# Decoder layers on one Trainium2 core: fp32 probabilities and values in the multi-head attentions, another load order, three banks for the last experts, and a new table of times

## The chip, the cores and the metric

The kernel runs on one core of a Trainium2 chip. The metric is the device time of one execution in microseconds (us). Three timed executions of the kernel before took 771.61, 771.83 and 775.64 us; the median is 771.83 us.

## What is computed

The reference is a chain of two decoder layers on `x` of 32 sequences x 64 tokens x 128 features, with a context `ctx_1024` of the same size. Cut to what matters:

```python
# layer 0
x = layernorm(x + self_attention(x))      # 16 heads of 8, causal; beta*softmax + alpha*Id - gamma*mean
x = layernorm(x + cross_attention(x, c))  # 16 heads of 8, context c
x = layernorm(x + ternary_ffn(x))         # quantised x and weights, depthwise conv of 3 taps, 512 hidden
# layer 1
x = layernorm(x + rotary_attention(x))    # one head of 128
x = layernorm(x + cross_attention(x, c))  # 16 heads of 8, context c
h = attention(x)                          # one head of 128, keys only of the own sequence
x = layernorm(x + moe(h))                 # 8 experts, all evaluated, softmax gate, 128 -> 512 -> 128
```

Three of these attentions have 16 heads of 8 features. In each, probabilities `p = softmax(q k')` of 64 x 64 per head and sequence are multiplied by values `v` of 64 x 8.

## The kernel before, in words

**Jobs.** The 2048 tokens are cut into eight jobs of 256 tokens (four sequences). Jobs alternate between two streams `s`, 0 and 1, each with its own PSUM banks `pS`, `pT`, `pG` (scores, transposes, results). A job runs through all of both layers up to `x6`, the input of the experts. The experts of all jobs share the banks `pZ` (gate and hidden units) and `pY` (down products).

**Order.** There is no scheduler at run time. Each engine (PE = TensorE, DVE = VectorE, ACT = ScalarE, POOL = GpSimd, SP = SyncE, which only issues DMAs) has one generator for the setup, one for each job (`job_tensor`, `job_vector`, ...) and one for the experts of each job (`experts_tensor`, ...). A generator yields a nominal time and then issues a few instructions; `in_time` always resumes the one with the lowest time. The times therefore only fix the order of instructions on each engine. What really waits is decided by semaphores. `Job.start` is the start of a job (74.05 apart), `WHEN` holds the places within a job ("keys" is its first work, "mha0" to "mha2" the three 16-head attentions, "x1" the transposes behind the first layer norm, "x6" its last), and they are stretched by 1.35. `UNIT` is the nominal distance of the units of the experts.

**A 16-head attention** takes four steps `i` of 8 heads x 128 tokens. Of each step, PE forms scores in `pS` (`scores`), DVE takes the maximum (`row_max`) and subtracts it (`shift`), ACT takes exp (`exps`), and PE transposes the result into `pT` (`transpose_probs`). ACT then copies `pT` to fp16 (`probs_hi`), and DVE subtracts that copy from `pT` for a second fp16 part (`probs_lo`). PE multiplies (`attend`): for each of 8 pairs of heads and sequences, the high part by a value block of 36 columns (18 of high, 18 of low values, the 9th of each head a one that sums the row), and the low part by the 18 high ones. After every second step ACT copies the products with the low values out (`out_lo`), and DVE adds them to the others (`out_sum`) and multiplies by the reciprocal of the sums (`out_norm`). The values are split in the same way, by `values_hi` on ACT and `values_lo` on DVE, two instructions for each of the three attentions.

**The experts of a job** are 40 units: for each of 8 experts four blocks of 128 hidden units (`up`: three fp16 matmuls into `pZ`, then a ReLU on ACT) and one matmul that spreads the gate. Three units later each block is multiplied by its fp32 down weights (`down`, into `pY`). `up` of a unit waits until ACT has read the one bank of the unit before. After the fourth block DVE scales `pY` by the gate, and POOL adds it to `acc`.

Of the kernel before, what the change touches and what calls it, by code (L numbers as in the profile page):

```python
# [45 lines left out]
LOADS = 5  # L46
# [21 lines left out]
LEAD = 20.0  # L68
CYCLE = 148.1
OFFSET = 74.05  # L70
STRETCH = 1.35
STEP = 2.4
EXPERTS_AFTER = 1.5
GATES = 5.0
UNIT = 1.43
TURN = GATES + (UNITS + LAG) * UNIT + 7.0
WHEN = {"keys": 0.0, "values": -18.6, "spread0": 4.6, "mha0": 6.5, "k2": 17.8, "ln0": 20.1, "x1": 22.0,
# [90 lines left out]
def allocate(nc, ctx):  # L168
# [64 lines left out]
    k.olo = sb("olo", [P, 2, D])  # L233
# [84 lines left out]
    k.loaded = sems("loaded")  # L318
    k.base_a = sems("base_a")
# [11 lines left out]
    k.values_hi = sems("values_hi")  # L331
    k.values_lo = sems("values_lo")
# [37 lines left out]
def shared_buffers(nc, k):  # L370
# [10 lines left out]
    k.hqb = [k.pt[:, s, 0, 0, :].bitcast(BF16) for s in STREAMS]  # L381
    k.hqT = [k.pt[:, s, 0, 1, :].bitcast(BF16).rearrange("p (b m) -> p b m", b=HB) for s in STREAMS]
# [114 lines left out]

def setup_sync(nc, sp, k, ins):

    w1, w2, conv = k.stage[:, 0], k.hh[:, 0, 0:2].rearrange("p b t -> p (b t)"), k.hh[:, 1].rearrange("p b t -> p (b t)")  # L500
    yield 0.5
    sp.dma_start(k.wp[:, EARLY * P:], ins["wp"][:, EARLY * P:]).then_inc(k.w_rest_in, 16)
    yield 13.0
    sp.dma_start(w1, ins["w1c"]).then_inc(k.ternary_in, 16)
    sp.dma_start(w2, ins["w2c"]).then_inc(k.ternary_in, 16)
    yield 15.0
# [13 lines left out]
    for piece in range(PIECES):  # L520
        yield 50.0 + 4.0 * piece
# [21 lines left out]
def setup_scalar(nc, act, k, ins):  # L543

    yield 0.0
    act.dma_start(k.consts[:], ins["consts"]).then_inc(k.consts_in, 16)
    act.dma_start(k.wp[:, 0:EARLY * P], ins["wp"][:, 0:EARLY * P]).then_inc(k.w_in, 16)
# [3 lines left out]
    yield 3.0  # L551
# [5 lines left out]
    yield 4.0  # L557
# [12 lines left out]
    for piece in range(PIECES):  # L570
        yield 56.0 + 4.0 * piece
# [5 lines left out]
def setup_gpsimd(nc, pool, k):  # L577
# [17 lines left out]
    yield 27.0  # L595
# [4 lines left out]
    for tap in range(3):  # L600
        yield 32.0 + 3.0 * tap
# [3 lines left out]
    for piece in range(PIECES):  # L605
        yield 57.0 + 4.0 * piece
# [5 lines left out]
def setup_vector(nc, dve, k):  # L612
# [11 lines left out]
    yield 20.0  # L624
# [3 lines left out]
    yield 23.0  # L628
# [6 lines left out]
    yield 25.0  # L635
# [5 lines left out]
    yield 26.0  # L641
# [8 lines left out]
    yield 35.0  # L650
# [8 lines left out]
    yield 49.0  # L659
# [5 lines left out]
def job_sync(nc, sp, k, J, ins):  # L665
# [53 lines left out]
def job_tensor(nc, pe, k, J):  # L719
# [263 lines left out]
def job_scalar(nc, act, k, J):  # L983
# [62 lines left out]
    def out_lo(m, t):  # L1046
        n = J.times(3 * TS, TS * m + t)
        act.wait_ge(k.attended[s], J.times(3 * STEPS, STEPS * m + 2 * t + 2))
        if n:
            act.wait_ge(k.out_sum[s], 2 * n)  # L1050
# [771 lines left out]
```

## Time and profile before

| | |
|---|---|
| median of three timed executions | 771.83 us |
| the profiled execution | 771.1 us, span of its instructions 769.3 us |
| PE busy | 629.9 us (82%) |
| DVE busy | 529.2 us (69%) |
| ACT busy | 401.0 us (52%) |
| POOL busy | 141.4 us (18%) |

The span is read from the first to the last instruction of the program. A busy time is the union of an engine's records. Records of PE overlap, since matmuls are pipelined: the start of one to the start of the next is what a matmul costs in a row of many. A fp32 matmul leaves two records (a transpose leaves one), so 256 fp32 matmuls stand as x512.

### The profile page before, as it was taken

How to read it: one execution, taken by the hardware profiler on the slowest of the kernel's cores; microseconds unless marked ns; L12 is line 12 of the kernel's file. 1: busy time of each engine (PE TensorE's matmuls, PEld its weight loads, DVE VectorE, ACT ScalarE, POOL GpSimd, SP SyncE). 2: the span in 40 equal slices, each digit the busy share in tenths (PEclk: the TensorE clock that was granted, in tenths of full speed). 3: DMA queues.
4: the chain of work that ended last, by engine and by line, in shares of the span. 5: the costliest groups of instructions: out<-in, count | busy, mean ns of one | idle time of the engine just before them, and what ended most of it. 6: DMA issues, size and time to landing. Idle time of an engine off the chain costs nothing.

```text
span 769.3 us, 14434 instructions
## 1 busy us (share of the span) xinstructions
PE 629.9 (82%) x5234; PEld 417.7 (54%) x5234; DVE 529.2 (69%) x1429; ACT 401.0 (52%) x906; POOL 141.4 (18%) x193
## 2 busy tenths in 40 slices
PE   2545576678999899999998999899989998888685
PEld 2223244445666566657665767576656664555342
DVE  4744576848787888787878787878788777453201
ACT  2324233526665656565665566556656564454242
POOL 6312201010202120211211122112120212111111
PEclk9655678869999999999999999999999999999698
DMA  9234010011001200020003000300030000000000
GB/s 262 69 106 141 29 26 29 1 35 56 29 2 35 62 19 12 16 82 2 29 1 96 2 29 1 96 1 29 3 89 9 29 2 7 1 1 1 8 0 8
DMA packets 35945, 28.01 MB, mean 36 GB/s; under 512 B 3801, under 2 KB 32481, under 8 KB 35874
## 3 DMA queue, kind: packets, MB, share of 16 engines
q1 hardware_dynamic: 35154, 25.65, 11.2%
q10 hardware_dynamic: 720, 1.44, 0.6%
q8 instruction: 42, 0.69, 0.4%
q14 instruction: 29, 0.24, 0.1%
HBM read 19.73 MB, written 7.34 MB: 35 GB/s over the span
## 4 chain that ended last, share of the span: by engine, by line
PE 56%; DVE 19%; ACT 12%; issue 5%; POOL 5%; DMA 1%; SPq 0%; POOLq 0%; ACTq 0%; DVEq 0%
PE pY L1569 12%; PE pS L727 7%; PE pT L802 6%; PE pT L727 5%; PE pG L817 4%; PE pZ L1539 4%; PE pS L791 3%; ACT hh L1625 3%; DVE x L1290 3%; PE pZ L1541 3%; PE pZ L1540 3%; PE pG L727 2%; POOL rstd L1478 2%; DVE pt L1222 2%; PE pG L765 2%
## 5 line engine op out<-in xcount | busy, mean ns | idle before, releaser
L1569 PE MATMUL pY<-hh,w2e 128*128 128x256 f32 x512 | 162.9, 401 | 0.0
L1625 ACT ACTIVATE hh<-pZ,cols 128x256 f32<-128x256 f32 x256 | 121.4, 474 | 75.9 <-PE pZ L1541 75.6
L1720 POOL TENSOR_TENSOR acc<-acc,ym 128x256 f32<-128x256 f32 x64 | 47.2, 737 | 314.9 <-DVE ym L1683 314.9
L1036 ACT CAST pt<-pT 128x512 f16<-128x512 f32 x96 | 56.1, 585 | 64.1 <-PE pT L802 64.1
L1539 PE MATMUL pZ<-x6h,w1e 128*128 128x256 f16 x256 | 72.1, 282 | 19.0 <-ACT hh L1625 15.7
L1569 PEld LDWEIGHTS pY<-hh,w2e 128*128 128x128 f32 x512 | 79.0, 193 | 11.7 <-issue 3.8
L1207 DVE TENSOR_REDUCE mx<-pS 128x8 f32<-128x512 f32 x96 | 66.0, 688 | 24.4 <-PE pS L791 24.1
L1222 DVE TENSOR_TENSOR pt<-pT,pt 128x512 f16<-128x512 f32 x96 | 65.5, 683 | 18.5 <-ACT pt L1036 18.0
L817 PE MATMUL pG<-vb,pt 128*64 128x36 f16 x768 | 54.8, 192 | 20.8 <-DVE pt L1222 13.1
L1541 PE MATMUL pZ<-x6h,w1e 128*128 128x256 f16 x256 | 70.9, 277 | 0.0
L1540 PE MATMUL pZ<-x6h,w1e 128*128 128x256 f16 x256 | 70.8, 277 | 0.0
L1478 POOL TENSOR_TENSOR rstd<-ve,half 128x2 f32<-128x2 f32 x40 | 28.1, 704 | 231.4 <-DVE ve L1283 230.6
L817 PEld LDWEIGHTS pG<-vb,pt 128*64 128x64 f16 x768 | 45.5, 115 | 45.1 <-DVE pt L1222 29.1
L1043 ACT ACTIVATE pr<-sx 128x512 f32<-128x512 f32 x96 | 60.4, 629 | 16.7 <-DVE sx L1215 15.8
L1215 DVE TENSOR_TENSOR sx<-pS,mx 128x512 f32<-128x512 f32 x96 | 66.2, 689 | 2.6
L802 PE MATMUL pT<-consts,pr 128*128 128x128 f32 x384 | 65.6, 297 | 1.9 <-ACT pr L1043 1.1
L1683 DVE TENSOR_TENSOR ym<-pY,gB 128x256 f32<-128x256 f32 x64 | 26.9, 421 | 47.2 <-PE pY L1569 45.2
L802 PEld LDWEIGHTS pT<-consts,pr 128*128 128x128 f32 x384 | 45.5, 148 | 16.9 <-issue 9.8
L1539 PEld LDWEIGHTS pZ<-x6h,w1e 128*128 128x128 f16 x256 | 25.0, 97 | 51.2 <-ACT hh L1625 38.7
L818 PE MATMUL pG<-vb,pt 128*64 128x18 f16 x768 | 52.4, 180 | 0.0
L727 PE MATMUL pS<-xT,wp 128*128 128x256 f32 x96 | 32.5, 438 | 18.9 <-DMA sx<-in_x 13.8
L818 PEld LDWEIGHTS pG<-vb,pt 128*64 128x64 f16 x768 | 46.0, 117 | 0.0
(204 smaller groups left out, 1183.2 us busy)
## 6 DMA issues: line engine op xcount, KB each, us to landing
k_scratch<-kh SPq DMA_DIRECT2D x48, 128.0 KB, 1.8
ks<-k_scratch SPq DMA_DIRECT2D x96, 64.0 KB, 2.0
sx<-in_x SPq DMA_DIRECT2D x16, 128.0 KB, 3.0
stage<-in_w1e SPq DMA_DIRECT2D x8, 256.0 KB, 3.5
w2e<-in_w2e SPq DMA_DIRECT2D x8, 256.0 KB, 4.5
xT<-in_xT SPq DMA_DIRECT2D x8, 128.0 KB, 2.3
cT<-in_cT SPq DMA_DIRECT2D x8, 128.0 KB, 2.5
x<-in_x SPq DMA_DIRECT2D x8, 128.0 KB, 2.6
```

Source lines behind the costliest of these rows:

```text
L727: return nc.tensor.matmul(o, a, b, start=start, stop=stop)
L802: last = nc.tensor.transpose(T_[:, p * P:(p + 1) * P], k.pr[:, s, n % 2, p * P:(p + 1) * P], ident)
L817: nc.tensor.matmul(o, k.pt[:, s, n % 2, 0, tok], v, start=True, stop=False, skip_group_check=True)
L818: last = nc.tensor.matmul(o[:, 0:VW], k.pt[:, s, n % 2, 1, tok], v[:, 0:VW], start=False, stop=True, skip_group_check=True)
L1207: V.tensor_reduce(k.mx[:, s, n % 2, :], S_.rearrange("p (h s) -> p h s", s=S), AX_X, ALU.max).then_inc(k.shifted[s], 1)
L1215: V.tensor_tensor(k.sx[:, s, n % 2, :].rearrange("p (h s) -> p h s", s=S), S_.rearrange("p (h s) -> p h s", s=S), k.mx[:, s, n % 2, :, Non ...
L1222: V.tensor_tensor(k.pt[:, s, n % 2, 1, :], T_, k.pt[:, s, n % 2, 0, :], ALU.subtract).then_inc(k.probs_lo[s], 1)
L1539: nc.tensor.matmul(o, a[0], b[0], start=start, stop=False)
L1540: nc.tensor.matmul(o, a[0], b[1], start=False, stop=False)
L1541: return nc.tensor.matmul(o, a[1], b[0], start=False, stop=stop)
L1569: nc.tensor.matmul(down_bank(k), k.w2e[:, cols], k.hh[:, e % 2, j, :], start=(j == 0), stop=(j == EB - 1)).then_inc(k.down_b, 1)
L1625: nc.scalar.activation(k.hh[:, e % 2, j, :], up_bank(k), ACT.Relu, bias=k.cols[:, B1COL + b:B1COL + b + 1]).then_inc(k.up_read, 1)
```

## The change

It has five parts.

1. **fp32 probabilities and values.** `probs_hi` and `probs_lo` become one ACT copy of `pT` to an fp32 tile (`probs_in`). `attend` is one fp32 matmul of 18 columns per pair, 8 instead of 16. `out_lo` and the addition in `out_sum` are gone: DVE takes the reciprocal straight from PSUM (`out_recip`), and multiplies PSUM by it (`out_norm`).
2. **Values.** One fp32 copy each. Those of the first attention are copied by DVE, the others by ACT (`values_in`).
3. **Loads.** SP issues `xT`, `cT` and `x` of job 0 before the large weight block `wp[:, EARLY*P:]`; ACT issues the early weights before the constants. The first projection waits for `xT` and `cT` alone, no longer for all five loads.
4. **The last experts** (job 7) use three banks for `up` in turn (`pZ` and the free `pS`, `pT` of stream 0), and two for `down` (`pY`, `pG`).
5. **Times.** `START`, `STRETCH`, `UNIT`, `EXPERTS_AFTER` have one value per job, `WHEN` is new, `NUDGE` moves single places of a job, and the setup's times are stretched by `prepare`.

```diff
-LEAD = 20.0
-CYCLE = 148.1
-OFFSET = 74.05
-EXPERTS_AFTER = 1.5
-UNIT = 1.43
+START = [46.8, 121.1, 194.75, 268.75, 342.6, 416.3, 489.95, 563.655]
+EXPERTS_AFTER = [1.0, -3.8, -3.3, -4.0, -4.0, -4.0, -4.0, -2.0]
+UNIT = [1.433, 1.446, 1.434, 1.434, 1.439, 1.43, 1.44, 2.445]
+SETUP = 1.4581
...
-    k.pt = sb("pt", [P, 2, 2, 2, PAIRS * P // 2], F16)
+    k.pt = sb("pt", [P, 2, 2, PAIRS * P // 2])
...
+def prepare(t):
+
+    return 20.0 + (t - 20.0) * SETUP
...
     def attend(m, i):
-        pe.wait_ge(k.probs_lo[s], n + 1)
+        pe.wait_ge(k.probs_in[s], n + 1)
         if i == 2:
-            pe.wait_ge(k.out_sum[s], 2 * J.times(3 * TS, TS * m + t))
+            pe.wait_ge(k.out_norm[s], J.times(3 * TS, TS * m + t))
         for b in range(NB):
             for p in range(PAIRS // 2):
...
-                nc.tensor.matmul(o, k.pt[:, s, n % 2, 0, tok], v, start=True, stop=False, skip_group_check=True)
-                last = nc.tensor.matmul(o[:, 0:VW], k.pt[:, s, n % 2, 1, tok], v[:, 0:VW],
-                                        start=False, stop=True, skip_group_check=True)
+                last = nc.tensor.matmul(G_[S * b:S * b + S, pair * VW:(pair + 1) * VW], k.pt[:, s, n % 2, tok],
+                                        k.vb[m][:, SEQS * s + NB * t + b, pair, :],
+                                        start=True, stop=True, skip_group_check=True)
...
+    pe.wait_ge(k.loaded_T[s], 32 * J.times(1, 1))
     project("k0", k.xT, S_[:, 0:ST])
+    pe.wait_ge(k.loaded[s], 16 * LOADS * J.times(1, 1))
...
-        nc.scalar.copy(k.pt[:, s, n % 2, 0, :], T_).then_inc(k.probs_hi[s], 1)
+        nc.scalar.copy(k.pt[:, s, n % 2, :], T_).then_inc(k.probs_in[s], 1)
...
-    def probs_lo(m, i):
-        V.tensor_tensor(k.pt[:, s, n % 2, 1, :], T_, k.pt[:, s, n % 2, 0, :], ALU.subtract).then_inc(k.probs_lo[s], 1)
...
+def up_bank(k, J, n):
+
+    return (k.pZ[:, 0:ST], bank_s(k, 0)[:, 0:ST], bank_t(k, 0)[:, 0:ST])[n % up_banks(J)]
...
-        else:
-            pe.wait_ge(k.up_read, first)
+        if n >= up_banks(J):
+            pe.wait_ge(k.up_read, first - up_banks(J) + 1)
```

Three places show how instructions move. A row is source line, operation, output<-inputs, size. Line numbers differ between the two kernels: L1207 is L1222 after the change (`row_max`), L1215 is L1230 (`shift`), L1229 is L1238 (the reciprocal), L1239 is L1246 (`out_norm`).

**DVE, the end of the first attention of one job** (with the rotary attention's softmax of the other job between). Before:

```order
L1207 TENSOR_REDUCE mx<-pS 128x8
L1311 TENSOR_REDUCE sm<-pr 128x2
L1215 TENSOR_TENSOR sx<-pS,mx 128x512
L1222 TENSOR_TENSOR pt<-pT,pt 128x512
L1229 RECIPROCAL rd<-pG 128x16
L1231 TENSOR_TENSOR osum<-pG,olo 128x128
L1314 RECIPROCAL sm<-sm 128x2
L1239 TENSOR_TENSOR osum<-osum,rd 128x128
L1246 SCALAR_TENSOR_TENSOR z<-osum,rows,om 128x128
```

After the change:

```order
L1222 TENSOR_REDUCE mx<-pS 128x8
L1314 TENSOR_REDUCE sm<-pr 128x2
L1230 TENSOR_TENSOR sx<-pS,mx 128x512
L1238 RECIPROCAL rd<-pG 128x16
L1317 RECIPROCAL sm<-sm 128x2
L1246 TENSOR_TENSOR osum<-pG,rd 128x128
L1252 SCALAR_TENSOR_TENSOR z<-osum,rows,om 128x128
```

The subtraction `pt<-pT,pt` and the addition `osum<-pG,olo` are no longer there.

**PE, from the projection `k2` of that job to the transposes of its first layer norm** (the second `pG<-consts,x`; the first belongs to the other job, `pZ` are units of the experts). Before:

```order
L727 MATMUL pS<-xT,wp 128x256
L765 MATMUL pG<-consts,x 128x128 x2
L1539 MATMUL pZ<-x6h,w1e 128x256
L1540 MATMUL pZ<-x6h,w1e 128x256
L1541 MATMUL pZ<-x6h,w1e 128x256
L727 MATMUL pS<-qh,spread_q 128x256 x4
L727 MATMUL pT<-qh,spread_q 128x256 x4
```

After the change:

```order
L758 MATMUL pS<-xT,wp 128x256
L1552 MATMUL pZ<-x6h,w1e 128x256
L1553 MATMUL pZ<-x6h,w1e 128x256
L1554 MATMUL pZ<-x6h,w1e 128x256
L1582 MATMUL pY<-hh,w2e 128x256
L758 MATMUL pS<-qh,spread_q 128x256 x4
L758 MATMUL pT<-qh,spread_q 128x256 x4
L1566 MATMUL pZ<-gTh,sel 128x256
L796 MATMUL pG<-consts,x 128x128 x2
```

The transposes now stand behind one more unit, a down product, the other job's spread queries and a gate unit.

**PE, the first units of the last experts.** Before:

```order
L1594 MATMUL pY<-gT,b 128x256
L1539 MATMUL pZ<-x6h,w1e 128x256
L1540 MATMUL pZ<-x6h,w1e 128x256
L1541 MATMUL pZ<-x6h,w1e 128x256
L1539 MATMUL pZ<-x6h,w1e 128x256
L1540 MATMUL pZ<-x6h,w1e 128x256
L1541 MATMUL pZ<-x6h,w1e 128x256
```

After the change:

```order
L1609 MATMUL pY<-gT,b 128x256
L1552 MATMUL pZ<-x6h,w1e 128x256
L1553 MATMUL pZ<-x6h,w1e 128x256
L1554 MATMUL pZ<-x6h,w1e 128x256
L1552 MATMUL pS<-x6h,w1e 128x256
L1553 MATMUL pS<-x6h,w1e 128x256
L1554 MATMUL pS<-x6h,w1e 128x256
L1552 MATMUL pT<-x6h,w1e 128x256
```

The order is the same; each unit goes to another bank than the one before it.

## Rows read from the trace of the kernel before

**Rows 1.** The page: busy time by engine, and the chain that ended last by engine.
```profile
PE 629.9 (82%) x5234; PEld 417.7 (54%) x5234; DVE 529.2 (69%) x1429; ACT 401.0 (52%) x906; POOL 141.4 (18%) x193
...
PE 56%; DVE 19%; ACT 12%; issue 5%; POOL 5%; DMA 1%; SPq 0%; POOLq 0%; ACTq 0%; DVEq 0%
```

**Rows 2.** Timeline (start, length): first copies of jobs 1, 2, 7; job 7's experts.
```profile
91.24 0.37 ACT L995 CAST kh<-pS 128x256 f16<-128x256 f32 x1 [0.32 <-PE pS L727]
...
174.02 0.35 ACT L995 CAST kh<-pS 128x256 f16<-128x256 f32 x1
...
569.92 0.35 ACT L995 CAST kh<-pS 128x256 f16<-128x256 f32 x1
...
717.16 1.22 PE L1594 MATMUL pY<-gT,b 8*128 8x256 f32 x2 [0.45 <-ACT gT L1634]
```

**Rows 3.** Windows: length, busy PE PEld DVE ACT POOL, granted clock, DMA share, GB/s.
```profile
91.00:178.00 87.00, 62.81 (x530) 40.12 (x528) 61.47 (x171) 36.27 (x80) 7.33 (x10) 0.78 0.11 33
...
415.00:494.00 79.00, 73.05 (x656) 50.26 (x654) 63.91 (x177) 48.34 (x112) 14.09 (x20) 1.00 0.11 31
```

**Rows 4.** PE's groups in 421:500: count, busy us, mean ns, idle before.
```profile
L1569 PE MATMUL pY<-hh,w2e 128*128 128x256 f32 x64 | 20.1, 396 | 0.0
...
L1539 PE MATMUL pZ<-x6h,w1e 128*128 128x256 f16 x33 | 9.1, 277 | 2.0 <-ACT hh L1625 1.8
```

**Rows 5.** PE's timeline: the first, largest and last of its 22 late starts.
```profile
421.51 0.28 PE L901 MATMUL pT<-identb,pt 128*128 128x128 bf16 x2
...
446.93 0.44 PE L765 MATMUL pG<-consts,x 128*128 128x128 f32 x2 [1.01 <-DVE x L1290]
...
499.85 0.28 PE L1539 MATMUL pZ<-x6h,w1e 128*128 128x256 f16 x1 [0.73 <-ACT hh L1625]
```

**Rows 6.** The chain that ended last, in one cycle: start, us, what.
```profile
440.66 0.61 DVE pt L1222
...
441.92 0.27 ACT olo L1051
...
442.47 0.15 DVE osum L1231
...
492.27 0.49 ACT vb L1029
```

**Rows 7.** Groups over the whole span: count, busy us, mean ns, idle before.
```profile
L1625 ACT ACTIVATE hh<-pZ,cols 128x256 f32<-128x256 f32 x256 | 121.4, 474 | 75.9 <-PE pZ L1541 75.6
...
L1222 DVE TENSOR_TENSOR pt<-pT,pt 128x512 f16<-128x512 f32 x96 | 65.5, 683 | 18.5 <-ACT pt L1036 18.0
```

**Rows 8.** PE's timeline: first and last of one attend's 16; values' fp32 matmuls.
```profile
430.28 0.20 PE L817 MATMUL pG<-vb,pt 128*64 128x36 f16 x1
...
430.68 0.18 PE L818 MATMUL pG<-vb,pt 128*64 128x18 f16 x1
...
331.85 1.15 PE L727 MATMUL pG<-wp,cT 128*64 128x64 f32 x32
```

**Rows 9.** Timeline of the start.
```profile
17.77 0.69 DVE L626 TENSOR_REDUCE ws<-stage 128x1 f32<-128x512 f32 x1 [7.70 <-DMA hh<-in_w2c]
...
24.33 0.68 DVE L1194 CAST qs<-pT 128x512 f16<-128x512 f32 x1
...
25.69 0.64 PE L791 MATMUL pS<-ks,qs 128*64 128x256 f16 x4
```

**Rows 10.** Timeline and one window of the last experts.
```profile
718.31 0.39 PE L1539 MATMUL pZ<-x6h,w1e 128*128 128x256 f16 x1
...
755.53 0.28 PE L1553 MATMUL pZ<-gTh,sel 64*128 64x256 f16 x1
...
760.55 0.28 PE L1553 MATMUL pZ<-gTh,sel 64*128 64x256 f16 x1
...
762.36 0.42 DVE L1683 TENSOR_TENSOR ym<-pY,gB 128x256 f32<-128x256 f32 x1 [3.62 <-PE pY L1569]
...
722.00:727.00 5.00, 4.53 (x14) 2.61 (x15) 0.00 (x0) 1.73 (x4) 0.00 (x0) 0.50 0.00 0
```

More of the change, by code:

```diff
@@ L45 @@
 EARLY = 5
-LOADS = 5
+LOADS = 3
 COLS = ["k1", "v1", "k2", "v2", "fq", "fk", "q1", "q2"]
@@ L87, in __init__, with then @@
         self.n, self.s, self.c = n, n % 2, n // 2
-        self.start = LEAD + self.c * CYCLE + self.s * OFFSET
-        self.experts = self.at("end") + EXPERTS_AFTER
+        self.start = START[n]
+        self.experts = self.at("end") + EXPERTS_AFTER[n]
         if before is not None:
-            self.experts = max(self.experts, before.experts + TURN)
+            self.experts = max(self.experts, before.then(GATES + 7.0, UNITS + LAG))
     def at(self, place, after=0.0):
-        return self.start + STRETCH * (WHEN[place] + after)
-    def then(self, after):
-        return self.experts + after
+        return self.start + STRETCH[self.n] * (WHEN[place] + NUDGE.get(self.n, {}).get(place, 0.0) + after)
+    def then(self, after, units=0):
+        return self.experts + after + units * UNIT[self.n]
     def filled(self, name):
@@ L1044, in exps @@
                              ).then_inc(k.exps[s], 1)
[L1046 to L1050, printed above, removed]
[L1051 removed]
     def multi_head(m):
         for i in range(STEPS + 2):
[L1055 to L1057 removed]
             if 1 <= i <= STEPS:
                 yield J.at(f"mha{m}", STEP * i + 0.6)
[L1060 removed]
+                probs_in(m, i - 1)
             if i < STEPS:
@@ L1353, in job_vector @@
     lo("k2")
-    yield from layer_norm(0, "ln0", k.attn_out, TS * J.times(3, 1), k.x1)
+    yield from layer_norm(0, "ln0", k.attn_out, J.times(TS, TS), k.x1)
     yield from queries(1, "x1")
@@ L1509, in unit, with up_at, tail, up_banks @@
     return n // (EB + 1), n % (EB + 1)
-def up_at(J, n):
-    return J.then(GATES + n * UNIT)
+def up_at(J, n, after=0.0):
+    return J.then(GATES + after, n)
 def is_block(n):
     return 0 <= n < UNITS and n % (EB + 1) < EB
-def up_bank(k):
-    return k.pZ[:, 0:ST]
-def down_bank(k):
-    return k.pY[:, 0:ST]
-DONE = GATES + (UNITS + LAG) * UNIT
+def tail(J):
+    return J.n == JOBS - 1
+def up_banks(J):
+    return 3 if tail(J) else 1
+def up_bank(k, J, n):
+    return (k.pZ[:, 0:ST], bank_s(k, 0)[:, 0:ST], bank_t(k, 0)[:, 0:ST])[n % up_banks(J)]
+def down_bank(k, J, e=0):
+    return bank_g(k, 0)[:, 0:ST] if tail(J) and e % 2 else k.pY[:, 0:ST]
 def experts_tensor(nc, pe, k, J):
@@ L1565, in down @@
             pe.wait_ge(k.acc_init, J.n + 1)
-        if j == 0 and e:
-            pe.wait_ge(k.y_scaled, EXPERTS * J.n + e)
+        if j == 0 and e > tail(J):
+            pe.wait_ge(k.y_scaled, EXPERTS * J.n + e - tail(J))
         cols = slice((EB * e + j) * P, (EB * e + j + 1) * P)
-        nc.tensor.matmul(down_bank(k), k.w2e[:, cols], k.hh[:, e % 2, j, :], start=(j == 0), stop=(j == EB - 1)
+        nc.tensor.matmul(down_bank(k, J, e), k.w2e[:, cols], k.hh[:, e % 2, j, :], start=(j == 0), stop=(j == EB - 1)
                          ).then_inc(k.down_b, 1)
     yield J.then(0.2)
+    if tail(J):
+        pe.wait_ge(k.lo_done[0], J.split("x6"))
     pe.wait_ge(k.lo_done[s], J.split("x6"))
```

203 lines of the change are left out of this document (91 added, 112 removed), and 37 rows, old and new, of tables (NUDGE, WHEN).

## The prediction, as put on record

> **What bounds the kernel now.** I read the page first. PE is busy 82% of the span and DVE 69%, and the chain that ended last spends 56% on PE, 19% on DVE, 12% on ACT [rows 1]. So no engine bounds it alone. The reader should see a chain that runs over PE most of the time and leaves it again and again.
>
> Next the landmarks. Job 1 starts at 91.24, job 2 at 174.02, job 7 at 569.92 us [rows 2]. Five cycles from job 2 to job 7 take (569.92 - 174.02) / 5 = 79.18 us each. Before them lie 91.2 us with job 0 alone, and 82.8 us in which job 1 joins. Behind them lie 147.2 us from job 7's start to its first expert matmul, at 717.16, and 52 us of last experts. In the steady window DVE has 63.9 of 79 us of work, and PE 73.05, at full clock [rows 3].
>
> PE's busy time flatters it, since each record includes a pipeline tail. Spacing tells more: 256 fp16 columns at 2.4 GHz, the level of the full clock, are 0.107 us, and an fp32 record takes twice that. Count times spacing over the groups of a cycle, of which the two largest kinds are 64 fp32 records of down products at 0.217 us (13.9 us) and some 98 fp16 records of hidden units at 0.109 (10.7 us) [rows 4], comes to about 60 us. The other 19 are late starts. 22 of them are of 0.15 us or more and sum to 9.6 us; the first is 0.27, the largest 1.17, the last 0.89 us [rows 5]. The other 9 us are slivers of 0.02 to 0.15 between matmuls of unlike shape, about the same after the change.
>
> **The change, part by part.**
>
> *What goes.* The chain of a cycle holds four kinds of removed work: the low probabilities 0.61, the copy `olo` 0.27, the addition 0.15, a value copy 0.49 [rows 6]. `olo` and the addition stand in it twice. Sum: 0.61 + 0.54 + 0.30 + 0.49 = 1.94, say 2.0 us a cycle. On or off the chain DVE loses 12 subtractions of 0.683 [rows 7], 8.2 us, and some 3 us of additions and value subtractions, of its 63.9. This shortens the queues in which the transposes' and layer norms' operands are late [rows 5].
>
> *What `attend` costs.* It is on PE and nearly always on the chain. Its 16 fp16 records start within 0.40 us, 0.03 apart in one half of the columns of PE, the second half starting 0.15 us after the first [rows 8]. After the change it leaves 16 fp32 records with 18 columns. The trace has no such record. The nearest row is the fp32 value projection, 64 wide: 32 records in 1.15 us, the last of which lasts 0.22, so 0.03 apart with both halves side by side, and 0.06 in one half [rows 8]. If that price is the weights', a half takes 8 x 0.06 = 0.48 instead of 0.25, and an attend 0.57 to 0.7 us instead of 0.40. If it is the 64 streamed columns', 18 columns cost no more than now. Both ends: +0 and +0.3 us; should the halves not overlap at all, +0.56. I take +0.2, nearer the fp32 row, for the weights stay 64 wide. 12 attends make +2.4 us a cycle.
>
> The Trainium skill (TensorE: Matmul & The Clock Gate, LDWEIGHTS (loading the stationary operand)) says that a weight load takes its number of columns divided by 1.2 GHz, whatever the rows. By it 16 loads of 64 columns cost the same before and after, 53 ns each, and the attend stays as it is (rival B). The fp16 rows, 30 ns apart, are below that figure, and the fp32 ones, 60 ns apart, near it.
>
> *What the times do.* Of the late starts the largest, 1.17 us, is the transposes of `x1`, late by the first layer norm (DVE, POOL, DVE) [rows 5]. The new order puts one unit, a down product, eight spread matmuls and a gate matmul ahead of them. At the spacings above these are 0.33 + 0.43 + 0.87 + 0.11 = 1.7 us, of which the spread only changes places. Part of the late starts behind ACT's `hh` (0.89 at the last) goes too, as ACT and DVE queues are shorter. I take two thirds of the 9.6 us as gone, 6.5. The cycle is then 79.2 - 6.5 + 2.4 = 75.1, say 75.0; the 2.0 us from the chain are among the 6.5, since it is where these waits come from. For five cycles -21 us.
>
> *The start.* DVE waits until 17.77 us for setup weights and forms the ternary ones before it copies the queries at 24.33; scores start at 25.69 [rows 9]. The new order has the key, query and value work ahead, and the first projection no longer waits for the `x` copies. I take scores 3 us earlier. By job 1's start job 0 has done two attentions, whose ends are shorter by 0.61 + 0.27 + 0.15 each. Sum: -5. In the next stretch the clock is 0.78 and DVE busy 61.5 of 87 [rows 3]; DVE loses about 10, a third of which I take to count: -3.5.
>
> *Job 7.* Alone with the experts of job 6, it has three attentions whose ends lie on the chain: -3 x (0.61 + 0.27 + 0.15) = -3.1, say -3.
>
> *The last experts.* The 40 units run from 718.31 to 762.36, 44.05 us, and in the warm part one expert takes 760.55 - 755.53 = 5.02 us: PE waits for ACT's ReLU, then ACT for PE [rows 10]. With three banks PE need not wait. Its work is four units of 0.33, a gate unit of 0.11 and four down products of 0.43, 3.15 us; ACT's is four ReLUs of 0.474 [rows 7] and a copy, some 2.5. I take 3.4. Early on the clock is 1.2 GHz (0.50) with PE already 4.53 of 5 us busy [rows 10], so there three banks give little. With some 9 us cold (five or six units) and 34 units warm at 0.68: about 31.5 us, -12.5. The ends: -15.5 (warm after 4 us), -8 (14 cold).
>
> *Sum.* -5 - 3.5 - 21 - 3 - 12.5 = -45, against the profiled execution's own 771.1: 726.1. The median is 0.7 above it: 727 us. The span would be about 724.
>
> **Rivals.**
>
> B, *attend costs nothing more and nearly all late starts go*. For it: 18 columns are few. Against: the weights are fp32. Cycle 79.2 - 7.2 = 72, -36; start -9, job 7 -4, last experts -14: -63, so 709 us.
>
> C, *the late starts stay*: the order has other waits in their place, say ACT's value copies ahead of the gate's copies, which stand there still. Then 79.2 - 2.0 + 2.4 = 79.6, +2; start -6, job 7 -3, last experts -12.5: -19.5, so 752 us. For it: the orders are alike for most rows. Against: the moved transposes.
>
> D, *slower*: fp32 attends with halves one behind the other, 16 x 0.06 = 0.96, +0.56 us each. Place: `attend` on PE, ahead of everything behind it in order. 12 x 0.56 = 6.7 a cycle, no late start absorbs it, and the chain gives back 2.0: 83.9, +23.5. Near half clock, in the two stretches of the start, an attend costs twice that, +1.1, for 8 + 8 of them +18, less 8.5. Job 7 +3. Last experts -12.5. Sum +23.5: 795 us. It decides from the point at which the attends cost more than the rest gives: the 21.5 us of start, job 7 and last experts over eight jobs, and the 2.0, is 4.7 a job or 0.4 us an attend.
>
> E, *three banks give nothing*, since DVE, POOL or a cold clock bound the last experts instead. DVE has 0.42 us an expert there [rows 10], which speaks against. 727 + 12.5 = 739 us.
>
> **How the numbers follow.** The forecast has 0.55 with its own range of 714 to 738, B 0.18, C 0.19, D 0.03, E 0.05. The predicted time is 727. The range reaches down near B and up to C: 704 to 753. Within 0.5% (3.9 us, what a measurement of this kernel can tell from no change) and slower can come only from D or from C with a dear attend: faster 0.95, same 0.02, slower 0.03.
>
> **What would show it.** Starts of jobs 2 to 7: 75.0 us apart, job 1's at 86, job 7's at about 540. An attend's 16 records start within 0.6 us (0.4: B; 0.9: D). No late start at `x1`'s transposes. DVE busy about 440 us. One warm last expert in 3.4 us, the whole stretch 31 to 32. I would be wrong most easily in the cycle: its 6.5 us of lost waits are a share that I chose, not one that a row shows.

## The result, and the profile after

The changed kernel takes 765.63 us (median of 20 runs, 762.14 to 772.24) against 773.6 us (771.61 to 777.29) for the one before: ratio 0.9902, 95% interval 0.9884 to 0.9921. It is 1% faster. The forecast was 727 us, 6% faster, with a range of 704 to 753 us: the direction is right, the size is wrong. Two executions of one kernel can differ by up to 1.3%, so that differences of 2 or 3 us between medians of four stay open.

The page of the changed kernel, as in [rows 1], with two of its groups:

```profile
PE 659.1 (86%) x5234; PEld 452.9 (59%) x5234; DVE 449.1 (59%) x1253; ACT 381.7 (50%) x842; POOL 137.0 (18%) x193
...
PE 60%; ACT 6%; DVE 4%; issue 3%; POOL 1%; POOLq 0%; DVEq 0%; ACTq 0%
PE pY L1582 13%; PE pG L849 8%; PE pS L758 7%; PE pT L836 5%; PE pZ L1552 4%; PE pT L758 4%; PE pS L825 3%; PE pZ L1554 3%; PE pZ L1553 3%; PE pG L758 3%; ACT hh L1640 2%; PE pZ L1566 2%; PE pG L796 1%; PE pG L1582 1%; ACT pt L1145 1%
...
L1222 DVE TENSOR_REDUCE mx<-pS 128x8 f32<-128x512 f32 x96 | 66.2, 690 | 86.5 <-PE pS L825 86.4
...
L849 PE MATMUL pG<-vb,pt 128*64 128x18 f32 x1536 | 91.9, 219 | 8.8 <-ACT pt L1071 6.2
```

VectorE's (DVE's) busy time fell as intended, from 529 to 449 us, and PE's rose by 29 us. The chain needs care: the shares of the page sum to 98% before and to 74% after, since the chain of the changed kernel can be followed back only to 191 us, where it breaks off. So its 4% for DVE can't be held against the 19% before, in which the start is counted. From 203.2 us to the end, where both chains are whole, PE holds 60% of the chain before and 82% after (341 and 458 us), DVE 14% and 6%, and POOL 6% and 1%. `attend` (L849) alone has 59 us of it, 11%. What DVE and POOL gave up moved onto PE.

Next the landmarks, as in [rows 2] (timeline: start, length):

```profile
92.17 0.37 ACT L1030 CAST kh<-pS 128x256 f16<-128x256 f32 x1 [0.45 <-PE pS L758]
...
171.83 0.37 ACT L1030 CAST kh<-pS 128x256 f16<-128x256 f32 x1 [0.52 <-PE pS L758]
...
575.79 0.37 ACT L1030 CAST kh<-pS 128x256 f16<-128x256 f32 x1 [0.51 <-PE pS L758]
...
724.14 1.22 PE L1609 MATMUL pY<-gT,b 8*128 8x256 f32 x2 [0.45 <-ACT gT L1649]
```

Between these rows, and from the last to the end of the span (us; the same rows of each kernel, differences worked out):

| kernel | job 1 starts | jobs 1 to 2 | a cycle (jobs 2 to 7, a fifth) | job 7 to its experts | last experts | span |
|---|---|---|---|---|---|---|
| before | 91.24 | 82.78 | 79.18 | 147.24 | 52.15 | 769.31 |
| after | 92.17 | 79.66 | 80.79 | 148.35 | 37.93 | 762.07 |
| tail_only | 91.58 | 82.76 | 79.22 | 148.52 | 38.12 | 757.10 |
| fp32_old_times_dve_back | 92.69 | 83.38 | 82.02 | 155.31 | 37.97 | 779.46 |
| fp32_old_times | 92.53 | 80.63 | 81.82 | 151.21 | 37.33 | 770.81 |
| split_new_times | 92.64 | 89.06 | 86.88 | 156.92 | 37.44 | 810.48 |
| halves_by_turns | 87.72 | 76.21 | 78.26 | 144.53 | 37.82 | 737.57 |
| turns_old_times | 88.24 | 80.62 | 79.11 | 145.86 | 38.04 | 748.30 |
| split_by_turns | 91.13 | 83.95 | 78.05 | 145.45 | 37.62 | 748.41 |
| turns_dve_work_back | 89.82 | 85.35 | 79.79 | 147.41 | 38.35 | 759.89 |
| turns_keys_first | 85.41 | 75.84 | 78.24 | 144.51 | 37.85 | 734.83 |
| turns_values_later | 86.33 | 76.91 | 78.26 | 144.47 | 37.82 | 736.83 |
| turns_values_behind_gate | 84.54 | 78.04 | 77.95 | 145.55 | 38.60 | 736.47 |
| one_fp16_part | 84.15 | 77.06 | 75.37 | 139.22 | 37.42 | 714.70 |

After minus before: +0.93, -3.12, 5 x +1.61 = +8.06, +1.11, -14.22: -7.24 in all. The last experts gave 14.2 us. All the rest together, on which the forecast had set -32.5 us, cost 7. A row is one profiled execution. Those of fp32_old_times and turns_old_times are 3.9 and 4.8 us above the medians of their kernels, and turns_values_later, a second execution of the order of turns_keys_first, shows what a column can differ by: 0.9, 1.1 and 0.02 us in the first three.

**Attend.** The timeline of one steady attend after:

```profile
432.98 0.90 PE L849 MATMUL pG<-vb,pt 128*64 128x18 f32 x16
```

Its 16 records stand in one row. The single records, read from the trace, start at 0, 80, 139, 197, 255, 314, 372 and 430 ns in the first half of the columns of PE, and at 261, 340, ... and 690 ns in the second. So a half gets a record every 58 ns, where the fp16 attend [rows 8] had one every 31. The second half starts only as the fifth record of the first does, and so it is, 5 or 6 ns behind the fifth, in all 96 attends after and in all 96 before. From the first start to the last are 0.69 us against 0.40: +0.29 us.

**Late starts.** In the window from 425.0 to 505.7, 22 starts are late by 0.15 us or more, just as many as in [rows 5], and they sum to 7.9 us, from 9.6. How many there are, and their sum, hangs on the spacing that is taken as due for each shape; the fall of 1.7 us is what counts. Two of the three largest, and the steady one behind the transposed `xT`:

```profile
500.09 0.48 PE L1609 MATMUL pY<-gT,b 8*128 8x256 f32 x1 [0.84 <-ACT gT L1649]
...
504.84 0.34 PE L933 MATMUL pT<-identb,pt 128*128 128x128 bf16 x3 [0.97 <-ACT pt L1145]
...
430.28 0.48 PE L758 MATMUL pS<-xT,wp 128*128 128x256 f32 x1 [0.46 <-ACT xT L1040]
```

The wait at `x1`'s transposes is gone, as forecast. In its place waits for ScalarE (ACT) have grown: the gate `gT` is 1.01 us late by spacing, from 0.71, and the quantised `pt` 1.14, from 0.48.

Windows, as in [rows 3]:

```profile
92.00:171.00 79.00, 62.06 (x478) 41.38 (x477) 47.68 (x131) 31.95 (x65) 13.10 (x15) 0.76 0.18 56
...
425.00:505.00 80.00, 75.70 (x647) 53.57 (x646) 53.70 (x154) 45.16 (x102) 14.02 (x20) 1.00 0.10 31
```

DVE has 53.7 of 80 us now, and its first operation of each attention step waits for PE's scores for 86.5 us in all (the group of L1222 above). DVE still waits for PE far more than PE for DVE in the steady cycle.

**The start**, to hold against [rows 9]:

```profile
6.26 1.19 PE L758 MATMUL pS<-xT,wp 128*128 128x256 f32 x2 [6.26 <-DMA cT<-in_cT]
...
12.03 1.22 PE L758 MATMUL pS<-x,consts 128*128 128x128 f32 x4 [4.58 <-DMA sx<-in_x]
...
14.15 2.95 SPq L715 DMA_DIRECT2D k_scratch<-kh  x4
...
18.87 0.69 DVE L657 TENSOR_REDUCE ws<-stage 128x1 f32<-128x512 f32 x1 [1.77 <-DMA hh<-in_w2c]
...
21.53 3.66 SPq L722 DMA_DIRECT2D ks<-k_scratch  x8
...
22.62 0.59 ACT L1058 CAST qs<-pS 128x512 f16<-128x512 f32 x1 [4.28 <-PE pT L758]
...
25.77 0.64 PE L825 MATMUL pS<-ks,qs 128*64 128x256 f16 x4
```

The first projection runs at 6.26, the queries are stacked 1.7 us earlier, and the scores start at 25.77, where they stood before at 25.69. The stacked keys `ks` go over memory. Their write is issued at 14.15 instead of 19.41, but SyncE's queue can issue the reads only at 21.53, as before (21.73).

### The profile page after: what moved, and what is told of

Same layout as the page of the kernel before. It is cut to its first block, busy times and chain, and to the rows that moved or that the text cites. A ratio compares the mean times of both kernels' runs of the same rounds, so it can differ in the third digit from the quotient of the medians.

```text
span 762.1 us, 14144 instructions
## 1 busy us (share of the span) xinstructions
PE 659.1 (86%) x5234; PEld 452.9 (59%) x5234; DVE 449.1 (59%) x1253; ACT 381.7 (50%) x842; POOL 137.0 (18%) x193
## 4 chain that ended last, share of the span: by engine, by line
PE 60%; ACT 6%; DVE 4%; issue 3%; POOL 1%; POOLq 0%; DVEq 0%; ACTq 0%
PE pY L1582 13%; PE pG L849 8%; PE pS L758 7%; PE pT L836 5%; PE pZ L1552 4%; PE pT L758 4%; PE pS L825 3%; PE pZ L1554 3%; PE pZ L1553 3%; PE pG L758 3%; ACT hh L1640 2%; PE pZ L1566 2%; PE pG L796 1%; PE pG L1582 1%; ACT pt L1145 1%
## 5 line engine op out<-in xcount | busy, mean ns | idle before, releaser
L1640 ACT ACTIVATE hh<-pZ,cols 128x256 f32<-128x256 f32 x235 | 111.3, 474 | 85.2 <-PE pZ L1554 84.2
L1582 PE MATMUL pY<-hh,w2e 128*128 128x256 f32 x480 | 152.8, 400 | 0.0
L1222 DVE TENSOR_REDUCE mx<-pS 128x8 f32<-128x512 f32 x96 | 66.2, 690 | 86.5 <-PE pS L825 86.4
L849 PEld LDWEIGHTS pG<-vb,pt 128*64 128x64 f32 x1536 | 82.3, 145 | 33.6 <-issue 19.7
L849 PE MATMUL pG<-vb,pt 128*64 128x18 f32 x1536 | 91.9, 219 | 8.8 <-ACT pt L1071 6.2
L1071 ACT COPY pt<-pT 128x512 f32<-128x512 f32 x96 | 56.1, 585 | 66.2 <-PE pT L836 66.0
L1582 PEld LDWEIGHTS pY<-hh,w2e 128*128 128x128 f32 x480 | 73.8, 192 | 11.2 <-issue 3.0
L1552 PE MATMUL pZ<-x6h,w1e 128*128 128x256 f16 x235 | 65.6, 279 | 6.4 <-ACT hh L1640 4.4
L1230 DVE TENSOR_TENSOR sx<-pS,mx 128x512 f32<-128x512 f32 x96 | 66.0, 687 | 2.0
L1554 PE MATMUL pZ<-x6h,w1e 128*128 128x256 f16 x235 | 64.5, 275 | 0.0
L1553 PE MATMUL pZ<-x6h,w1e 128*128 128x256 f16 x235 | 64.5, 274 | 0.0
L825 PE MATMUL pS<-ks,qs 128*64 128x256 f16 x384 | 45.0, 299 | 2.7 <-DVE sx L1230 1.5
L1293 DVE TENSOR_SCALAR x<-z,mv,rstd 128x128 f32<-128x128 f32 x80 | 31.3, 433 | 15.1 <-POOL rstd L1483 14.8
L758 PE MATMUL pS<-w1c,xqh 128*128 128x512 f16 x144 | 36.9, 406 | 0.0
```

Source lines behind the costliest of these rows:

```text
L758: return nc.tensor.matmul(o, a, b, start=start, stop=stop)
L825: last = nc.tensor.matmul(S_[S * b:S * b + S, 256 * g:256 * g + 256], k.qs[:, 2 * half + g, lo:lo + S], k.ks[m][:, 2 * half + g, :, lo:lo ...
L849: last = nc.tensor.matmul(G_[S * b:S * b + S, pair * VW:(pair + 1) * VW], k.pt[:, s, n % 2, tok], k.vb[m][:, SEQS * s + NB * t + b, pair, ...
L1222: V.tensor_reduce(k.mx[:, s, n % 2, :], S_.rearrange("p (h s) -> p h s", s=S), AX_X, ALU.max).then_inc(k.shifted[s], 1)
L1230: V.tensor_tensor(k.sx[:, s, n % 2, :].rearrange("p (h s) -> p h s", s=S), S_.rearrange("p (h s) -> p h s", s=S), k.mx[:, s, n % 2, :, Non ...
L1552: nc.tensor.matmul(o, a[0], b[0], start=start, stop=False)
```

## The experiments

Ratios are to the kernel before, timed on the same chip (its medians there: 774.16, 773.57, 774.46 and 774.19 us).

**tail_only.** The kernel before, with the new banks alone:

```diff
-        bank = up_bank(k)
+        bank = up_bank(k, J, n)          # for job 7: pZ, pS, pT in turn
-    nc.tensor.matmul(down_bank(k), ...
+    nc.tensor.matmul(down_bank(k, J, e), ...   # for job 7: pY, pG in turn
```

> The kernel before with the three and two banks of the last experts alone. Theory: the wait for the one bank is what these experts cost, whatever stands ahead of them. The stretch from job 7's first expert matmul to the end falls from 52.2 to about 38 us, the cycles of jobs 2 to 7 stay at 79.2 us, and the time falls by 13 to 15 us, to about 0.982 of before: more than the whole change gave. Rival: the gain needs the new table of times, and less than 8 us come.

Measured: 760.03 us (758.89 to 761.89), ratio 0.9822 (0.9781 to 0.9862). One part of five gives more than all five. The others together cost 5.6 us. It is the theory's forecast: the stretch of the last experts is 38.12 us and the cycle stays (79.22).

**halves_by_turns.** The changed kernel, with two loops of `attend` exchanged:

```diff
-        for b in range(NB):
-            for p in range(PAIRS // 2):
+        for p in range(PAIRS // 2):
+            for b in range(NB):
```

> The changed kernel with the two loops of attend exchanged, so that its matmuls go to the two column halves of PE by turns. Theory A: an attend takes 0.69 us since each half takes 58 ns a record and the halves overlap only from the fifth record on. By turns the 16 records start within 0.44 to 0.50 us. If the attend lies on the path, the cycle falls by 12 x 0.2 = 2.4 us or more, from 80.8 to 78.0 to 78.4, and the time by 18 to 24 us, to about 742. Rival B: the attend has become shorter than what PE waits for anyway, the late starts take its place, and the time stays within 4 us of the changed kernel's.

Measured: 740.25 us (739.47 to 744.07), ratio 0.9574 (0.953 to 0.9617). The same 16 fp32 records now read so:

```profile
417.18 0.65 PE L849 MATMUL pG<-vb,pt 128*64 128x18 f32 x16
```

Each record of one half starts 6 or 7 ns before its neighbour in the other, and 0.44 us hold all starts. Two lines are worth 25 us: 2.5 a cycle, 4.5 before job 1, 3.5 from job 1 to 2, and 3.8 behind job 7's start. Of the 4.5, 1.2 are no gain of the loops: the first scores, ahead of any attend, start at 24.53 in this execution and at 25.77 after, and at 25.78 in one_fp16_part with the same loads. This is theory A. Near half clock (the column of granted clock is 0.54 from 14 to 92 us) an attend after the change takes 1.22 us, and by turns 0.77.

**split_by_turns.** The exchange in the other arithmetic: the kernel before with the new banks and the two loops exchanged.

> The kernel before (probabilities and values as two fp16 parts, its own times) with three banks for the last experts, and with its attend loops exchanged, so that the two column halves of TensorE get a matmul by turns. What is left out: nothing. Theory A (two halves of the array work side by side whenever they are fed by turns, in fp16 as in fp32): the 16 records of an attend need 0.25 to 0.30 us instead of 0.40, a cycle loses 12 x 0.12 = 1.5 us (79.2 to 77.7), and the end comes at 743 to 748 us against 760 with the banks alone. Theory B (records cannot start closer than the 26 ns seen, and the order only matters for fp32): attend stays at 0.40, cycle 79.2, 758 to 761 us.

Measured: 750.5 us (747.84 to 752.41), ratio 0.9707 (0.9679 to 0.9735); 9.5 us below tail_only. Each row of its timeline holds one record of either half:

```profile
32.11 0.24 PE L817 MATMUL pG<-vb,pt 128*64 128x36 f16 x2 [1.40 <-DVE pt L1222]
32.18 0.21 PE L818 MATMUL pG<-vb,pt 128*64 128x18 f16 x2
```

Steady, the 16 starts lie within 0.25 us, from 0.40. So the order was costly in fp16 too, theory A, though 750.5 us lies above its 743 to 748. The cycle fell by 1.17 us for 12 x 0.147 = 1.76 us of attends, less than the 1.5 expected: 0.66 for one. By turns, fp32 is 0.19 us an attend dearer than the split.

**one_fp16_part.** The changed kernel with fp16 tiles `pt` and `vb`; the low parts are left out.

```diff
-        nc.scalar.copy(k.pt[:, s, n % 2, :], T_)
+        nc.scalar.copy(k.pth[:, s, n % 2, :], T_)     # fp16
```

The values `vb` become fp16 too.

> The changed kernel with probabilities and values rounded to fp16, one matmul of 18 columns each, halves one behind the other; the low parts are left out, so the output is that of fp16 attention. It prices an attend: 8 records, 0.2 us instead of 0.69. Theory A (an attend's length is on the path of the cycle nearly one for one: halves by turns took 0.253 us off each, 3.0 a cycle, and the cycle fell by 2.5): 12 x 0.49 x 0.83 = 4.9 us off 80.8, cycle 75.9, and 715 to 725 us in all. Theory B (below some length the cycle is held by the other waits, ScalarE's order among them): cycle 78, 738 us or more, no better than halves by turns.

Measured: 716.1 us (715.1 to 717.93), ratio 0.9266 (0.9241 to 0.9291). An attend is 0.13 us, the cycle 75.37.

```profile
407.03 0.31 PE L850 MATMUL pG<-vb,pth 128*64 128x18 f16 x8
```

From 0.69 to 0.13 us the cycle falls by 5.42 for 12 x 0.56 = 6.72 us: 0.81 for one, as with halves by turns (2.53 of 3.04: 0.83). Theory A. No floor from other waits shows down to 75.4 us.

This kernel also bounds the finding on halves. Its loops are those of the changed kernel, one half behind the other, with four records each. Yet the second half starts 12 to 14 ns behind the first in all 96 attends. In one steady attend the starts are 0, 52, 84 and 116 ns in one half and 14, 66, 97 and 129 in the other. With eight records a half (before and after) the ninth starts right behind the fifth, and with four the fifth right behind the first: each time four places on in program order. So up to four records for one half in a row cost no overlap here. What in the engine sets the four is not shown.

**fp32_old_times.** The changed kernel with the old `START`, `WHEN` and `UNIT`, and no `NUDGE`.

> The changed kernel, with loads, banks and fp32 attention, but the table of times of before. If the removed DVE and ACT work gives nothing and the attend's 12 x 0.29 = 3.5 us a cycle are all paid, the cycle is 79.2 + 3.5 = 82.7 us and the time about 775. If the removed chain work (2.0 us a cycle) comes back, 80.7 us and about 762, and the new table is worth nothing. The new table's worth is the difference to the changed kernel's 80.8 us.

Measured: 768.75 us (767.57 to 772.69), ratio 0.9941 (0.9918 to 0.9964). Both the time and the cycle of 81.82 us lie between the two cases. The new times are worth 3.1 us, 1.0 a cycle.

**split_new_times.** The reverse: the split attention of before with the new banks, loads and times.

> The attention in two fp16 parts as before, with the new loads, banks and table of times. It prices the table without the fp32 attend. If the new order takes away late starts as the prediction assumed (4.5 us of 9.6 beside those of the removed work), the cycle is about 75 us and the time about 730. If the order brings nothing, the cycle is 79 to 80 us and the time about 757, which is before less the last experts' 14. A cycle above 80 us says that the new table is the worse one for the old work.

Measured: 812.16 us (809.11 to 812.28), ratio 1.048 (1.0429 to 1.0531). For the old work the new table is dear, 7.7 us a cycle against tail_only (the new loads are in it too, but act before the cycles). Part of it is the clock: the mean granted clock is 0.88 against 0.92, and ten attends behind job 1's start ran at the lower level (0.57 to 0.64 us), three of them behind job 2's, against two in tail_only. How much, this run doesn't tell. An order is fitted to one set of operations.

**fp32_old_times_dve_back.** fp32_old_times, with VectorE work of the removed size:

```diff
+                dve.wait_ge(k.probs_in[s], n + 1)
...
+                V.tensor_tensor(k.again[:, k.agains % 2], k.pt[:, s, n % 2, :], k.pt[:, s, n % 2, :], ALU.subtract
+                                ).then_inc(k.again_done, 1)
```

> The changed kernel with the old times and the halves one behind the other (768.75 us), and with the 96 subtractions of 128x512 put back on VectorE as in turns_dve_work_back. It splits the step from the kernel with the banks alone (760.0 us) into the dearer attends and the removed VectorE work. Theory A (attends are paid nearly in full, 12 x 0.29 us a job, and the removed VectorE work gives back some 20 us, as it did with halves by turns): 785 to 795 us. Theory B (with the old order the removed work was worth nearly nothing, as the cycle of 81.8 us against 79.2 suggests by itself): 768 to 775 us.

Measured: 781.32 us (779.53 to 781.84), ratio 1.01 (1.0066 to 1.0133), between the two theories. It splits the step from tail_only (760.03) to fp32_old_times (768.75): +21.3 us for the dearer attends with what else came with them (loads, value copies), then -12.6 us for the 96 subtractions. In the cycle these are +2.80 and -0.20. So most of the gain lies elsewhere: between the two profiled executions it is 8.7 us, of which 1.0 are the five cycles, 2.8 lie from job 1 to 2 and 4.1 behind job 7's start. The other 4 us to the 12.6 come from the profiled execution of fp32_old_times, which is slow by as much; where, is not shown.

**turns_dve_work_back.** The same lines in halves_by_turns.

> The changed kernel with halves by turns, and with 96 subtractions of 128x512 put back on VectorE where the fp16 low parts of the probabilities used to be made (their results are used by nothing): some 0.6 us each, 12 a cycle, as much VectorE work as the change took away there. Theory A (VectorE's work was off the path that sets a cycle, and the removed work was worth 0.3 to 0.8 us a cycle at most): cycle 78.3 to 78.9, 740 to 745 us. Theory B (the prediction's: a late VectorE holds TensorE up, several us a cycle): cycle 81 or more, 758 us or more.

Measured: 761.58 us (760.05 to 762.24), ratio 0.9828 (0.979 to 0.9865): +21.3 us, where I expected at most 5. Theory A fell. The time is theory B's, but the cycle, 79.79 us, stays below its 81. DVE's group:

```profile
L1271 DVE TENSOR_TENSOR again<-pt 128x512 f16<-128x512 f32 x96 | 66.7, 695 | 18.7 <-ACT pt L1074 18.3
```

Nobody waits for these results; they cost through DVE's queue alone, in which each also waits for ACT's copy. A cycle pays 1.5 us for 12 x 0.695 = 8.3 us of work, 0.18 for one. The stretch from job 1 to 2, with 12 of them as well, pays 9.1: more than one for one. Its windows, in turns_dve_work_back:

```profile
89.80:175.20 85.40, 64.00 (x482) 41.81 (x482) 55.23 (x146) 32.44 (x66) 13.63 (x15) 0.70 0.17 52
```

and in halves_by_turns:

```profile
87.70:163.90 76.20, 58.63 (x481) 37.54 (x481) 47.60 (x132) 32.18 (x65) 13.12 (x15) 0.78 0.19 58
```

DVE has 7.6 us more, and the mean granted clock is 0.70 instead of 0.78: PE spends more of the stretch at 1.2 GHz. How much of the 9.1 us is the clock and how much the queue these runs don't tell.

**turns_old_times.** halves_by_turns with the old times.

> The changed kernel with halves by turns, and with the table of times of the kernel before. Theory A (the new times are worth a little whatever the attention costs: 3 us with the halves one behind the other): cycle 79.2 instead of 78.3, 743 to 747 us. Theory B (the new times were fitted to the slower attends): no loss, 738 to 741 us or less.

Measured: 745.41 us (745.25 to 750.19), ratio 0.9658 (0.9625 to 0.9691). Theory A: the new times are worth 5.2 us by turns, 3.1 without.

**turns_keys_first.** halves_by_turns, with the large load behind the first keys:

```diff
-    yield 2.0
-    sp.dma_start(k.wp[:, EARLY * P:], ins["wp"][:, EARLY * P:]).then_inc(k.w_rest_in, 16)
...
+    yield 54.0
+    sp.dma_start(k.wp[:, EARLY * P:], ins["wp"][:, EARLY * P:]).then_inc(k.w_rest_in, 16)
     yield prepare(65.0)
```

> The changed kernel with halves by turns, and with the large load of the weights (25 columns of tiles, the longest of the start) issued by SyncE behind the reads of the first stacked keys instead of at 2 us. Theory A (the keys' write to memory and their read back lie behind that load in the DMA engines, which is where the start lost its 3 us): the first scores start near 22.5 us instead of 25.8, job 1 starts 2 to 3 us earlier, 736 to 739 us against 740. Theory B (the first scores wait for the stacked queries or another load): 740 us, and if the weights now come late for k2, more.

Measured: 735.22 us (734.55 to 736.64), ratio 0.9514 (0.9494 to 0.9533): the fastest kernel that leaves nothing out. The first scores of halves_by_turns, and the start of this kernel:

```profile
20.42 3.67 SPq L722 DMA_DIRECT2D ks<-k_scratch  x8
...
24.53 0.64 PE L825 MATMUL pS<-ks,qs 128*64 128x256 f16 x4
```

```profile
18.68 3.66 SPq L722 DMA_DIRECT2D ks<-k_scratch  x8
...
22.38 0.43 SPq L545 DMA_DIRECT2D wp<-in_wp  x1
22.56 0.64 PE L825 MATMUL pS<-ks,qs 128*64 128x256 f16 x4
```

(The load that was moved is of 15 weight tiles, 20 less the 5 early ones, and not of 25.) The keys' reads are issued at 18.68 instead of 20.42 (21.53 after the change), and scores start at 22.56 instead of 24.53. In the two kernels below, which keep this edit, they start at 22.77 and 21.85; in all profiled kernels by turns without it not before 24.50. Theory A. The whole time is less sure: the repeat below gives 737.66, so the gain is 2.6 to 5.0 us.

**turns_values_later.** turns_keys_first, with a later time for the third attention's values on ACT:

```diff
     values_in(1)
+    yield J.at("values", 3.5)
     values_in(2)
```

> Halves by turns, keys before the large load, and on ScalarE the copies of the third attention's values (two of 0.5 to 0.65 us) moved 3.1 us later, behind the copies for the other job's gate (gT) and for its last hidden layer. Theory A (the starts that are late in the cycle are late by ScalarE's order: 0.84 us for gT, 0.69 us for the transposes behind it): both fall by half or more, a cycle loses 0.7 to 1.2 us (78.24 to 77.3), 727 to 731 us against 735.2. Theory B (what is late there is the chain from TensorE's result over ScalarE back to TensorE, which the order doesn't shorten, or the copies hit another wait): 734 to 738 us.

Measured: 737.66 us (735.16 to 741.6), ratio 0.9528 (0.9484 to 0.9572). The edit did nothing: this time was still below that of an instruction ahead of it in the same generator, so the order of instructions is that of turns_keys_first. It is a repeat of that kernel, 0.3% apart.

**turns_values_behind_gate.** The same with a time that moves them:

```diff
     values_in(1)
+    yield J.at("spread0")
     values_in(2)
```

> Halves by turns, keys before the large load, and on ScalarE the third attention's two copies of values now really stand behind gT, gTh and the next quantised copies (in the kernel turns_values_later their new due time was still earlier than that of the instruction ahead of them, so the order of every engine stayed what it was). Theory A (gT starts late by the four copies ahead of it): gT's late start of 0.84 us shrinks by 0.8, that of the transposes behind it by 0.3; a cycle of 78.25 us loses 0.5 to 1.1, 728 to 732 us against 735.2. Theory B (the copies only push something else on ScalarE that TensorE waits for): 734 to 738 us.

Measured: 739.52 us (736.63 to 741.71), ratio 0.9566 (0.9518 to 0.9613), no faster, and somewhat above the forecasts of both theories. The cycle did fall, by 0.3 us to 77.95, but the stretch from job 1 to 2 is 1.1 to 2.2 us longer. The timeline of turns_keys_first at the gate, and then of this kernel:

```profile
400.29 0.36 ACT L1649 COPY gT<-pZ 8x256 f32<-8x256 f32 x1
400.70 0.69 PE L1609 MATMUL pY<-gT,b 8*128 8x256 f32 x2 [0.67 <-ACT gT L1649]
```

```profile
401.38 0.36 ACT L1650 COPY gT<-pZ 8x256 f32<-8x256 f32 x1 [0.55 <-PE pZ L1604]
401.79 0.69 PE L1610 MATMUL pY<-gT,b 8*128 8x256 f32 x2 [0.45 <-ACT gT L1650]
```

ACT is now free and idles 0.55 us for PE before `gT`, and PE still waits 0.45 us for ACT behind it. By spacing the late start went from 0.83 to 0.62 us, and that of the quantised transposes behind from 0.69 to 0.96. That is theory B: the copies ahead of `gT` made 0.2 us of its wait, and the rest is the way PE to ACT to PE itself, which an emptier queue does not shorten. Whether the other late starts are of this kind was not tried.

## Why the prediction was wrong

**The step that failed** is "I take two thirds of the 9.6 us as gone, 6.5". The runs show 9.6 us becoming 7.9, still 22 late starts: 1.7 us gone instead of 6.5. With the attends at +3.5 instead of +2.4, these two terms make the cycle some 6 us longer than forecast (80.8 against 75.0), and five cycles 29 of the 39 us by which the forecast is off. turns_values_behind_gate shows why for the one tried: with nothing ahead of it on ACT, 0.62 of its 0.83 us stay. I had read each late start as a queue that removed work would empty. The largest, `x1`'s, was gone as forecast; others grew (`gT`, the quantised `pt`). The prediction said itself that this share was chosen and not shown by a row.

**The chain's 2.0 us a cycle** were hardly to be had either. (One of its four terms was no removed work: ACT still copies the values of two attentions, and those of the first went to DVE.) fp32_old_times_dve_back has the low parts and `olo` off the chain at the old order, with the subtractions only in DVE's queue: its cycle is +2.80 us over tail_only for 12 x 0.29 = 3.5 us of attends, which at the 0.81 to 0.83 for one of the other runs should cost 2.9. So about 0.1 us of the chain's 2.0 came back; at the 0.66 for one of split_by_turns none did. This is worked out from prices of other kernels, not measured by itself. That other paths stood right behind that chain is the likely reason, and not shown. The removed subtractions gave 0.2 more, the new times 1.0. Together: +2.8 - 0.2 - 1.0 = +1.6, the measured change of the cycle, against -4.2 forecast.

**Attend** was mis-sized, with the mechanism half right. The fp32 record is 58 ns in one half, the 60 I had read from the value projection. But I took +0.2 for halves side by side ("0.57 to 0.7"). They are so only in part: the second starts at 0.26 us, and an attend costs +0.29, the upper end of what I gave for halves side by side. The Trainium skill (TensorE: Matmul & The Clock Gate, Why this matters for your kernels) says that matmuls with few rows, put in distinct row groups, run concurrently, with starts 4 ns apart or less, and that few columns of weights in distinct column groups are symmetric. By turns the trace has 6 to 7 ns; with one half's eight records ahead of the other's it has 261 ns. The rule in the Trainium skill (TensorE: Matmul & The Clock Gate, LDWEIGHTS (loading the stationary operand)) that a load takes its columns over 1.2 GHz, 53 ns for 64, stood beside rival B. The trace agrees for fp16 at the lower level: split_by_turns has a half's records 53 ns apart at 32 us, where the clock is 1.2 GHz. At full clock it has 31 ns for fp16 and 58 for fp32, and after, at the lower level, 107 for fp32. So here the price follows the clock and the type, and not the columns alone.

**Rival D** deserved more than its 0.03. Its mechanism, halves behind one another, is, in part, the 25 us of halves_by_turns. Its point of decision was 0.4 us an attend; the measured 0.29 lies below, so the sign held. **Rival C** has the right picture, the late starts stay and ACT stands in the new ones, and gave 752 with +0.2 an attend, the nearest of the five times.

**The start**: -5 forecast, +0.9 measured. Scores did not come 3 us earlier, since the chain there went over the keys' way through memory behind the large load, and not over DVE's setup work. turns_keys_first shows it. Then each of the eight attends before job 1 starts costs +0.59 us (1.22 against 0.63, both at 1.2 GHz), 4.7 us in all; of this my forecast had nothing.

**Jobs 1 to 2**: -3.5 forecast, -3.1 measured, near by luck: by the table the dearer attends with the loads and copies add 0.6, the removed subtractions give 2.8 back, and the new times 1.0; the forecast had DVE alone. The same 96 operations give back 9.1 us there by turns. **Job 7**: -3 forecast, +1.1 measured. Here the banks add 1.3 (tail_only), the attends 6.8 (fp32_old_times_dve_back), and DVE's work gives 4.1 back and the new times 2.9. The forecast had set nothing for the attends.

**The last experts**: -12.5 forecast, -14.2 measured (tail_only alone: -14.0). Here the numbers came from rows: PE's work of 3.15 us an expert, and 4.5 us of busy PE in 5 while at 1.2 GHz [rows 10]. (The prediction's own sum, 9 + 34 x 0.68, is 32.1 us and not 31.5.) In the part at full clock the scalings of two experts, one behind the other, start 3.45 us apart (forecast 3.4):

```profile
748.87 0.42 DVE L1698 TENSOR_TENSOR ym<-pG,gB 128x256 f32<-128x256 f32 x1 [3.03 <-PE pG L1582]
...
752.32 0.42 DVE L1698 TENSOR_TENSOR ym<-pY,gB 128x256 f32<-128x256 f32 x1 [3.03 <-PE pY L1582]
```

## What to carry to other kernels

Where small matmuls fill half of the array, issue them to the halves by turns, or at most four records to one half in a row; look at the starts of single records, for a group's row hides the order. A wait of PE for another engine is a queue only if that engine was busy right up to the operation waited for: measure what stays when it is idle, before you credit it. In this kernel's steady cycle a dearer operation on the engine that holds most of the chain cost 0.7 to 0.8 for one, and a removed one on an engine that mostly waits gave 0 to 0.2. That price does not hold outside the cycle: in the stretch from job 1 to 2, in part at half clock, the same DVE work by turns cost more than one for one. And before two shares of a chain are compared, see that both chains reach back equally far.

## What the runs showed of the hardware

Two halves of the columns of PE, each with its own weights, start 6 to 7 ns apart when fed by turns, in fp16 (31 ns a record in each half) and fp32 (58 ns). Fed one half behind the other with eight records each, the second's first record starts with the fifth of the first (0.26 us in fp32, 0.15 in fp16), though its half is free; with four records each it starts 12 to 14 ns behind the first. At 1.2 GHz a half takes a record every 53 ns in fp16 and every 107 ns in fp32.

The granted clock in the records of the start can't always be taken as read. turns_keys_first and turns_values_later have the same order of instructions, and read 0.54 and 1.00:

```profile
14.00:85.00 71.00, 39.92 (x277) 23.96 (x276) 33.28 (x76) 19.54 (x38) 13.59 (x13) 0.54 0.27 84
```

```profile
14.00:85.00 71.00, 41.29 (x275) 24.56 (x274) 33.90 (x77) 19.34 (x38) 13.59 (x13) 1.00 0.25 83
```

Yet the attends of that stretch take 0.77 us from first to last start in both, against 0.44 later on: both ran it at the lower level.
